# Expert stages of a hybrid network: results stored in place order and fetched back by token

### Which function is being tuned?

```python
# top 2 (E = 8, F = 256)
probs = softmax(t @ router_w); vals, idx = top_k(probs, 2); w = vals / sum(vals)
hid = silu(einsum('td,edf->tef', t, w1)) * einsum('td,edf->tef', t, w3)
y = einsum('ted,te->td', einsum('tef,efd->ted', hid, w2), gate)
return res + y
# top 1 (E = 8, F = 512)
idx = argmax(probs); h = relu(xn @ W1[idx] + b1[idx])
y = (h @ W2[idx] + b2[idx]) * max(probs)
```

### What does the change do?

Each result block is stored by SyncE with a plain DMA into `rows_y` at its own places. POOL only gathers during the block loop. When all blocks are stored, POOL fetches, for each of the 16 token tiles (and each of the two choices in a top-2 stage), 128 rows of `rows_y` by place with an indirect DMA, group by group. VectorE waits for these instead of SyncE's loads. The scales of the groups stay behind this in POOL's program.

```diff
+        self.block_stored = [sem(f"block_stored{n}", 16) for n in range(STORES)]
     def stored(self, b):
-        return self.m.stored[b % STORES], 16 * (self.stores[b % STORES] + b // STORES + 1)
+        return self.block_stored[b % STORES](b // STORES, 16)
...
-    def scatter(self, pool, b):
-        at = bass.IndirectOffsetOnAxis(self.places.index[:, self.places.K - 1, b:b + 1], 0)
-        pool.wait_ge(*self.y_ready(b))
-        self.nc.gpsimd.indirect_dma_start(self.m.rows_y[0:self.places.K * ROWS_X, :], at, self.yb[b % STORES][:], None)\
-            .then_inc(self.m.stored[b % STORES], 16)
+    def store_blocks(self, sp):
+        for b in range(self.places.NB):
+            sp.wait_ge(*self.y_ready(b))
+            sp.dma_start(self.m.rows_y[b * P:(b + 1) * P, :], self.yb[b % STORES][:])\
+              .then_inc(self.block_stored[b % STORES].sem, 16)
+
+    def bring_back(self, pool, y):
+        self.all_stored(pool)
+        for g in range(NGROUP):
+            for k in range(self.places.K):
+                for t in range(g * GROUP, (g + 1) * GROUP):
+                    at = bass.IndirectOffsetOnAxis(self.places.posi[:, k * NT + t:k * NT + t + 1].bitcast(U32), 0)
+                    self.nc.gpsimd.indirect_dma_start(y(k, t), None, self.m.rows_y[0:self.places.NB * P, :],
+                                                              at).then_inc(self.m.returned[g], 16)
...
     def run(self, pool):
...
-        for b in range(n):
-            self.scatter(pool, b)
-            if b + SLOTS < n:
-                self.gather(pool, b + SLOTS)
+        for b in range(SLOTS, n):
+            self.gather(pool, b)
...
# experts_top2 (experts_top1 likewise, with one load a group)
             exchange.store_x(sp, tn, tn_ready)
-            exchange.all_stored(sp)
-            for g in range(NGROUP):
-                own = slice(g * GROUP, (g + 1) * GROUP)
-                for k in range(2):
-                    tokens = m.rows_y[k * ROWS_X:k * ROWS_X + NT * P, :].rearrange("(t p) d -> p t d", p=P)
-                    sp.dma_start(y[:, k, own, :], tokens[:, own, :]).then_inc(y_loaded[g].sem, 16)
-            for g in range(NGROUP):
-                sp.wait_ge(*y_loaded[g](0, 32))
+            exchange.store_blocks(sp)
...
             exchange.run(pool)
+            exchange.bring_back(pool, lambda k, t: y[:, k, t, :])
             for g in range(NGROUP):
                 fin.scales(nc, pool, m, g)
...
-                dve.wait_ge(*y_loaded[g](0, 32))
+                dve.wait_ge(*exchange.returned(g))
```

More of the change, by code:

```diff
@@ L429, in __init__ @@
         self.yb = [scope.sbuf(f"yb{n}", [P, D]) for n in range(STORES)]
-        self.fetches, self.stores = list(m.fetches), list(m.stores)
+        self.fetches, self.returns = list(m.fetches), m.returns
+        m.returns += places.K * GROUP
+        self.block_stored = [sem(f"block_stored{n}", 16) for n in range(STORES)]
         for b in range(places.NB):
             m.fetches[b % SLOTS] += 1
-            m.stores[b % STORES] += 1
         self.taken, self.y_ready = sem("xg_taken"), sem("yb_ready")
@@ L449, in gather, with returned @@
             .then_inc(self.m.fetched[b % SLOTS], 16)
-    def scatter(self, pool, b):
-        at = bass.IndirectOffsetOnAxis(self.places.index[:, self.places.K - 1, b:b + 1], 0)
-        pool.wait_ge(*self.y_ready(b))
-        self.nc.gpsimd.indirect_dma_start(self.m.rows_y[0:self.places.K * ROWS_X, :], at, self.yb[b % STORES][:], None)\
-            .then_inc(self.m.stored[b % STORES], 16)
+    def store_blocks(self, sp):
[11 more added lines that the diff above has]
+                                                              at).then_inc(self.m.returned[g], 16)
+    def returned(self, g):
+        return self.m.returned[g], 16 * (self.returns + self.places.K * GROUP)
     def run(self, pool):
@@ L1194, in experts_top2 @@
         hT_done, hT_ready, y_done, both_ready = sem("hT_done"), sem("hT_ready"), sem("y_done"), sem("both_ready")
-        y_loaded = [sem(f"y_loaded{g}", 32) for g in range(NGROUP)]
         block = scope.engines()
@@ L1952, in experts_top1 @@
         hT_ready, y_done = sem("hT_ready"), sem("y_done")
-        y_loaded = [sem(f"y_loaded{g}", 16) for g in range(NGROUP)]
         block = scope.engines()
@@ L1977, in _ @@
             exchange.run(pool)
+            exchange.bring_back(pool, lambda k, t: y[:, t, :])
             for g in range(NGROUP):
@@ L2141, in _ @@
             for g in range(NGROUP):
-                dve.wait_ge(*y_loaded[g](0, 16))
+                dve.wait_ge(*exchange.returned(g))
                 for t in range(g * GROUP, (g + 1) * GROUP):
@@ L2384, in program @@
         m.fetched = [ctx.enter_context(nc.semaphore(f"fetched{n}")) for n in range(SLOTS)]
-        m.stored = [ctx.enter_context(nc.semaphore(f"stored{n}")) for n in range(STORES)]
-        m.fetches, m.stores = [0] * SLOTS, [0] * STORES
+        m.returned = [ctx.enter_context(nc.semaphore(f"returned{n}")) for n in range(NGROUP)]
+        m.fetches, m.returns = [0] * SLOTS, 0
         m.rows_x = nc.dram_tensor("rows_x", (ROWS_X, D), F32).ap()
```

### Where does the old version spend its time?

How to read it: one execution, slowest core, us unless ns; L and a number is a source line. 1 busy time by engine, 2 the same in 40 slices (tenths; PEclk the granted TensorE clock), 3 DMA queues, 4 the chain that set the end, 5 groups by cost and what they waited for, 6 DMA issues and landing times. The chain is left out here.

```text
span 2124.6 us, 34128 instructions
## 1 busy us (share of the span) xinstructions
PE 1489.5 (70%) x10582; PEld 985.6 (46%) x10582; DVE 1197.5 (56%) x3668; ACT 781.5 (37%) x1950; POOL 457.5 (22%) x678
## 2 busy tenths in 40 slices
PE   4998699975738999999789996772444538543483
PEld 3666344453416777777644444441332335322352
DVE  3665588875235555555578887323555552367523
ACT  2544243341325666666433443332122212311232
POOL 1111211114740000000111111672101115401253
PEclk9999698886978999999878897896667659866597
DMA  5000300001123000000000000111000001100011
GB/s 173 15 10 13 107 5 5 5 11 35 50 61 101 3 2 5 2 2 2 5 6 5 5 2 20 45 49 54 5 0 5 5 21 36 42 20 5 27 37 54
DMA packets 55759, 56.19 MB, mean 26 GB/s; under 512 B 7944, under 2 KB 45968, under 8 KB 55568
## 3 DMA queue, kind: packets, MB, share of 16 engines
q1 hardware_dynamic: 47760, 39.16, 5.9%
q0 software_dynamic: 7936, 16.27, 2.6%
HBM read 30.96 MB, written 15.93 MB: 22 GB/s over the span
## 5 line engine op out<-in xcount | busy, mean ns | idle before, releaser
L454 POOL DMA_INDIRECT rows_y<-e_yb,e_p_index x124 | 122.5, 988 | 123.3 <-ACT e_yb L2094 79.8
L448 POOL DMA_INDIRECT e_xg<-rows_x,e_p_index x124 | 121.9, 983 | 116.1 <-DVE e_p_index L414 79.5
L1128 DVE RECIPROCAL lt_rden<-lt_psum_pv 128x256 f32<-128x256 f32 x64 | 112.5, 1758 | 29.5 <-PE lt_psum_pv L955 27.6
L1261 PE MATMUL e_psum_bank<-e_W,e_tT 128*128 x156 | 91.7, 671 | 44.0 <-ACT e_tT L1313 42.5
L2138 DVE TENSOR_SCALAR e_hT<-e_psum_bank,e_b 128x128 f32<-128x128 f32 x184 | 51.9, 344 | 120.0 <-PE e_psum_bank L2029 119.9
L1363 DVE TENSOR_TENSOR e_hid<-e_silu,e_psum_bank 128x256 f32<-128x256 f32 x78 | 32.9, 421 | 149.0 <-ACT e_silu L1323 149.0
L1548 ACT ACTIVATE at_wts<-at_masked,at_nmax 128x128 f32<-128x128 f32 (+1 forms) x256 | 113.0, 445 | 4.1 <-DVE at_nmax L1597 3.2
L1592 DVE COPY at_wtsT<-at_psum_bank 128x384 f32<-128x384 f32 x128 | 71.4, 558 | 73.7 <-ACT at_sizes L1540 55.1
L1038 ACT ACTIVATE lt_wts<-lt_psum_unit 128x768 f32<-128x768 f32 x128 | 97.2, 809 | 26.5 <-PE lt_psum_unit L931 26.1
L923 PE MATMUL lt_psum_unit<-mask_q,ident_bf 128*128 128x384 bf16 x256 | 79.4, 400 | 30.1 <-DVE lt_mx L1112 22.9
L1112 DVE TENSOR_REDUCE lt_mx<-lt_psum_unit 128x2 f32<-128x512 f32 x128 | 87.0, 680 | 0.0
(11 more groups left out here) (419 smaller groups left out, 4000.2 us busy)
## 6 DMA issues: line engine op xcount, KB each, us to landing
e_y<-rows_y SPq DMA_DIRECT2D x24, 256.0 KB, 4.2
rows_x<-tokens SPq DMA_DIRECT2D x1, 2496.0 KB, 14.4
lt_xin<-tokens SPq DMA_DIRECT2D x18, 128.0 KB, 2.0
e_W<-in_L_ffn_w SPq DMA_DIRECT2D x2, 1024.0 KB, 7.2
rows_x<-e_tn SPq DMA_DIRECT2D x8, 256.0 KB, 2.3
e_W<-in_L_ffn_W SPq DMA_DIRECT2D x1, 2048.0 KB
rows_x<-e_xn SPq DMA_DIRECT2D x8, 256.0 KB, 2.3
e_xg<-rows_x,e_p_index POOLq DMA_INDIRECT x124, 2.5
```

The source lines that it names most:

```text
L448: self.nc.gpsimd.indirect_dma_start(self.xg[b % SLOTS][:], None, self.m.rows_x, at)\
L454: self.nc.gpsimd.indirect_dma_start(self.m.rows_y[0:self.places.K * ROWS_X, :], at, self.yb[b % STORES][:], None)\
L1128: done = steps.done(nc.vector.reciprocal(rden[:, g % 2, :], pv[g % 2][:, 1, :]))
L1261: nc.tensor.matmul(ps_h[b % 2][:], tT[b % 2][:], w13[:, bass.ds(expert[b] * 2, 2 * F0)], start=True, stop=True)\
```

### What were the times without the change?

| | |
|---|---|
| time, median of 3 (range) | 2124.55 us (2123.55 to 2127.97) |
| time of the profiled execution | 2126.44 us |
| its span in the trace | 2124.6 us |
| mean granted TensorE clock | 0.836 |
| busy: PE, DVE, ACT, POOL | 70%, 56%, 37%, 22% |
| indirect DMAs: gathers, scatters | 124, 124 |
| POOL busy with gathers, scatters | 121.9 us, 122.5 us |

### What was expected?

The prediction took the engine chain at 2.50 us a block to bound the top-2 loops and POOL's serial fetches the stage ends. Twice 28 plus twice 13.4, less 4, gave +79 us: 2203 us, between 2188 and 2214.

### Faster or slower?

Change in run time: +3.0%.

| | before | after |
|---|---|---|
| time, median on the same chip | 2126.26 us | 2193.14 us |
| span of the profiled execution | 2124.6 us | 2190.8 us |
| POOL's indirect DMAs in a top-2 stage | 78 | 71 |
| POOL's indirect DMAs in a top-1 stage | 46 | 39 |

The ratio after to before is 1.0302, with a 95% interval of 1.0281 to 1.0323: the kernel became slower, by 67 us by the two medians and by 64 us (60 to 69) by the ratio.

A forecast was written before the change was run, and what follows sets the result against it.

The forecast's parts named there:

- POOL sets little in the top-2 loops: Top-2 block loops: taking the scatters from POOL frees only what POOL added to the chain, about 4 us over both.
- a chain through ScalarE, VectorE and TensorE: Top-2 block loops: these three engines turn out a result block every 2.50 us, nearly level with POOL's 2.55 us.
- the rival forecast: Top-2 loops: POOL's pace alone sets them, giving back up to 100 us, ending near 2107 us; faster had chance 0.04.
- The top-1 loops do not change: Top-1 block loops: every scatter waited for ScalarE's copy, so POOL sets nothing there.
- The fetches stand on the path at 1.27 us each: Stage ends, after all stores: 32 fetches take 40.6 us in a top-2 stage, 16 take 20.3 us in a top-1.
- the scales behind them: Stage ends, on POOL: the scales of four groups come after all fetches, about 1.8 us a group.
- The ends: Tails from last block copy to last normalization: +28 us in each top-2 stage, +13.4 us in each top-1 stage.
- the sum: Whole kernel: twice 28 and twice 13.4 us for the tails, less 4 us for the loops, is +79 us.

### Why was the prediction nearly right, and where it was off?

The main cause of the slowdown: 96 fetches are issued one by one by POOL at 1.25 us each after the last store, where before a few large loads brought the same bytes, and VectorE, the scales and the normalization wait for them. With the block stores kept, but the rows loaded back by SyncE with large loads in place order (so without the return to token order), the kernel took 2105.2 us, 1.1% less than before; with the fetches it took 2193.1 us. With 32 of the 96 fetches replaced by such loads it took 2154.7 us, some 40 us less. It is the instruction that costs, not its rows: fetches of 64 rows instead of 128 left it at 2192.4 us, while 96 plain DMAs of the same size from POOL, without row addresses, took 2128.0 us, no more than the kernel before.

- *POOL sets little in the top-2 loops, since a chain through ScalarE, VectorE and TensorE steps at 2.50 us.* The mechanism holds. With the scatters gone POOL waited for TensorE, and the loop still stepped at 2.50 us, so the rival forecast, that the loops fall to 1.3 us a block, was wrong. The gain was mis-sized: 4 us forecast, 7.6 measured (98.3 to 92.9 us and 94.9 to 92.7 us). The forecast divided a loop's whole length by its steps and set that against 2.50 us (its 2.58 us for the first loop should have been 2.60, which changes little). But the last two steps of a loop, where no further blocks enter, are short (2.22 and 0.62 us in both traces), so the other 36 steps of the first loop had taken 2.65 us on average before, more than the mean showed; after the change they took 2.50 us. Part of that was TensorE waiting for gathered rows: 13.1 us in its matmul rows for the top-2 stages before, 9.9 after, and of these none inside the loops.
- *The top-1 loops do not change.* They did not: 77.6 and 77.5 us before and after.
- *The fetches stand on the path at 1.27 us each, the scales behind them.* So it was in the order of the work. The ends were forecast at +28 and +13.4 us a stage, +82.8 in all, and measured at +26.4, +26.3, +12.5 and +12.6 us, +77.8 in all. Each fetch took 1.25 us, and the scales of four groups 7.1 us in a top-2 stage, where the sum had 7.6 us although its own 1.8 us a group make 7.2. As a cost of their own the scales hardly count: in the first top-2 stage the last fetched rows, VectorE's last group (ended at 648.2 us) and the scales of that group alone would have taken until some 650.0 us (an estimate), and the scales ended at 650.3.
- *What was missing: the close of the stage on POOL.* POOL ends a stage with a drain that takes longer the more DMAs it has issued in the stage, and the next stage waits for it. With 71 instead of 78 DMAs it took 6.11 us instead of 6.69. That is some 2.3 us over four stages here, in the change's favour, and it was no term of the sum.

Together: forecast +79 us, measured +67 us; 5 us of the difference are the ends, 3.6 the loops, 2.3 the drains, and the rest small differences in other stages. Each of these misses made the kernel faster than forecast, so none hid another.

The profile's duration of a POOL DMA must be read for what it is. In this trace a fetch lasts 0.94 us and its data land 2.5 us after its start, with the next fetch begun after 1.25 us, so two overlap and the sum goes by the issue, not by the landing. The Trainium skill says the same under "DMA Instruction — SWDGE (GPSIMD)" in "Perfetto Trace Analysis": the end shown is that of descriptor generation, not of the data. The trace agrees in that the data land 1.5 us after the end shown. The Trainium skill's "DMA: Bandwidth & Descriptors", in "Issuing engines are not separate DMA queues", says that spreading DMAs over engines saves only the time to initiate them, usually small beside the DMA itself. The rows agree for one of SyncE's plain transfers (0.43 us to issue, 1.9 us to landing), less so for one of POOL's fetches (1.25 of 2.5 us). And 32 fetches in a row add up their issue times and not their landings: issuing took 40 us, the last landing some 2.5 us.

### What carries over to other kernels?

Count the DMA instructions that fall behind the last result, and price each by the issue time of its engine in the rows: small transfers that are nearly free inside a loop with slack cost their issue time where a stage waits for all of them, in full as soon as they take longer than what else its end has to do. Here scattering to the final rows, block by block, hid 124 indirect DMAs in the loops but for 7.6 us (and 10 us of drains, below), and fetching by row at the end exposed 96 of them. When work leaves an engine in a loop, look first for the chain that would bound the loop without it, and leave the loop's short last steps out of the mean.

### What did the runs show of the hardware that was not expected?

POOL's drain at the end of a stage grows with the DMAs that it issued in the stage. The source line that closes a top-2 stage, of the kernel before, of the changed one, and, for the first stage, of the one with block stores and large loads by SyncE and no fetches (durations in ns):

```profile
L1168 POOLq DRAIN  x2: 6689/6690/6690, 629.5 to 1458.9; - x2
L1168 ACTq DRAIN  x2: 1659/1659/1659, 629.8 to 1459.2; - x2
```

```profile
L1182 POOLq DRAIN  x2: 6114/6116/6117, 650.1 to 1503.2; - x2
```

```profile
L1191 POOLq DRAIN  x1: 3501/3501/3501, 623.5 to 623.5; - x1
```

With 78, 71 and 39 POOL DMAs in the stage it took 6.69, 6.11 and 3.50 us; with 55 (half the fetches replaced by loads of SyncE) 4.81 us. Each step is 0.082 us a DMA. With 32 of the 71 fetching half the rows it was 6.11 us, with 32 of them plain 6.12 us: it is the number of DMAs that counts, not their rows or their form. The last of them had landed some 5 us or more before. In the kernel before, ScalarE's drain, which waits for the last normalization, ended at 631.4 us and POOL's at 636.2 us; the stage closed with POOL's. That is on the path. By 0.082 us the 124 scatters that the kernel with block stores and large loads did without are worth 10 us, and its trace has them: from the end of the last normalization to POOL's next work it took 4.5 us over the four stages, against 14.7 us before. This is why that kernel came out under its forecast range (2105 us where 2108 to 2120 was expected), and likewise the one in which SyncE issued 96 plain transfers (2107 us where 2112 to 2132 was expected). What POOL does in the drain was not separated.

An indirect DMA from POOL took 0.94 us plus 0.30 us to the next, 1.25 us from start to start; a plain one of the same size from POOL took 0.54 us from start to start, and from SyncE 0.47 us. What within the indirect instruction takes that time was not separated, nor was one fetch instruction for several tiles tried.
